# The causal mask of a self-attention, added by VectorE instead of by mask products in the score banks

**Profiler page.** How to read it: one execution, slowest core, us unless ns; L and a number is a source line. 1 busy time by engine, 2 the same in 40 slices (tenths; PEclk the granted TensorE clock), 3 DMA queues, 4 the chain that set the end, 5 groups by cost and what they waited for, 6 DMA issues and landing times. The chain is left out here.

```text
span 3238.3 us, 49887 instructions
## 1 busy us (share of the span) xinstructions
PE 2707.3 (84%) x15652; PEld 1846.4 (57%) x15653; DVE 1524.2 (47%) x3191; ACT 1168.4 (36%) x4437; POOL 842.2 (26%) x921
## 2 busy tenths in 40 slices
PE   2889879989889979999999988989881599999980
PEld 1555544545468867777777664444460366666650
DVE  3555656666643334454444556777752122222213
ACT  0444436565642224433333435656540011111110
POOL 1343433333322202221112222323225200000017
PEclk9889889999999989999999999999975799999995
DMA  7000000000000010000000003000031100100005
GB/s 270 1 0 0 0 20 11 19 11 17 3 1 0 0 30 1 0 0 0 0 0 0 0 3 140 7 15 7 7 105 68 55 32 29 32 32 32 32 27 152
DMA packets 71644, 93.83 MB, mean 29 GB/s; under 512 B 15905, under 2 KB 59553, under 8 KB 71073
## 3 DMA queue, kind: packets, MB, share of 16 engines
q1 hardware_dynamic: 59808, 58.47, 5.6%
q0 software_dynamic: 11776, 34.62, 3.0%
HBM read 61.60 MB, written 31.46 MB: 29 GB/s over the span
## 5 line engine op out<-in xcount | busy, mean ns | idle before, releaser
L635 ACT ACTIVATE l1a_probs<-l1a_score,l1a_negmax 128x144 f32<-128x144 f32 x512 | 187.2, 383 | 337.0 <-DVE l1a_negmax L768 337.0
L1343 PE MATMUL tile_h<-moe_w,tile_rowsT 128*128 x576 | 268.2, 609 | 2.3 <-DVE tile_rowsT L1409 0.6
L1397 ACT ACTIVATE tile_hid<-tile_h 128x512 f32<-128x512 f32 x144 | 86.0, 597 | 504.0 <-PE tile_h L1343 504.0
L1365 PE MATMUL tile_y<-moe_w,tile_hidT 128*128 x1152 | 260.5, 379 | 0.6 <-DVE tile_hidT L1417 0.6
L1365 PEld LDWEIGHTS tile_y<-moe_w,tile_hidT 128*128 128x128 f32 x1152 | 219.0, 190 | 60.6 <-issue 34.8
L1423 DVE COPY tile_res<-tile_y 128x256 f32<-128x256 f32 x72 | 30.6, 425 | 449.4 <-PE tile_y L1365 449.4
L635 ACT ACTIVATE l0x_probs<-l0x_score,l0x_negmax 128x128 f32<-128x128 f32 x512 | 180.5, 375 | 91.7 <-DVE l0x_negmax L768 91.5
L635 ACT ACTIVATE l1x_probs<-l1x_score,l1x_negmax 128x128 f32<-128x128 f32 x512 | 180.5, 374 | 91.7 <-DVE l1x_negmax L768 91.7
L387 POOL TENSOR_TENSOR l1x_probs<-l1x_probs,l1x_rinv 128x512 f32<-128x512 f32 x128 | 133.1, 1040 | 300.0 <-DVE l1x_rinv L782 300.0
L387 POOL TENSOR_TENSOR l0x_probs<-l0x_probs,l0x_rinv 128x512 f32<-128x512 f32 x128 | 132.4, 1040 | 282.6 <-DVE l0x_rinv L784 282.6
L385 POOL TENSOR_TENSOR l1a_mem_probs<-l1a_probs,l1a_rinv 128x64 f32<-128x64 f32 x128 | 37.4, 292 | 616.4 <-DVE l1a_rinv L784 616.1
(11 more groups left out here) (287 smaller groups left out, 6713.7 us busy)
## 6 DMA issues: line engine op xcount, KB each, us to landing
moe_rows_in<-zero SPq DMA_DIRECT2D x9, 1024.0 KB, 10.6
tile_rows<-moe_rows_in SPq DMA_DIRECT2D x72, 128.0 KB, 2.0
moe_rows_out<-tile_res POOLq DMA_DIRECT2D x72, 128.0 KB, 2.2
moe_w<-in_moe_w POOLq DMA_DIRECT2D x8, 1024.0 KB, 15.2
moe_w<-in_moe_w SPq DMA_DIRECT2D x8, 1024.0 KB, 12.2
x_res<-in_x SPq DMA_DIRECT2D x2, 2048.0 KB, 11.3
l0x_ctx<-in_ctx SPq DMA_DIRECT2D x8, 512.0 KB, 3.6
l1x_ctx<-in_ctx SPq DMA_DIRECT2D x8, 512.0 KB, 3.5
```

Source lines behind the costliest of these rows:

```text
L635: nc.scalar.activation(probs[:, s % held, n, :], score[s % ring][:, n, 0:keys], ACT.Exp, bias=negmax[:, s % held, n:n + 1], accum_out=rsum ...
L1343: mm = nc.tensor.matmul(h_ps[half][:], rowsT[:, k % 2, c, :], w1[:, c, bass.ds(e * HID + half * 512, 512)], start=(c == 0), stop=(c == DC ...
L1365: mm = nc.tensor.matmul(y_ps[:], hidT[:, f, :], w2[:, f, bass.ds(e * D, D)], start=(f == 0), stop=(f == FC - 1))
L1397: nc.scalar.activation(hid[:, half * 512:(half + 1) * 512], h_ps[half][:], ACT.Silu).then_inc(h_ready, 1)
```

**Old kernel.**

| what | value |
|---|---|
| median of 3 runs | 3238.21 us (3234.02 to 3240.44) |
| the profiled execution, its own time | 3240.04 us |
| its span in the profile | 3238.3 us |
| TensorE matmul busy | 2707.3 us, 84% |
| VectorE busy | 1524.2 us, 47% |
| ScalarE busy | 1168.4 us, 36% |
| GpSimd busy | 842.2 us, 26% |
| first and last start of score products in the stage | 1215.2 and 1921.7 us |

**Task.**

```python
k = jnp.concatenate([pmk, k], axis=3)
v = jnp.concatenate([pmv, v], axis=3)
sim = jnp.einsum('bwhid,bwhjd->bwhij', q, k) * scale
qi = jnp.arange(SEG)[:, None]
kj = jnp.arange(SEG + P)[None, :] - P
mask = (kj < 0) | (qi >= kj)
sim = jnp.where(mask, sim, -jnp.inf)
attn = jax.nn.softmax(sim, axis=-1)
out = jnp.einsum('bwhij,bwhjd->bwhid', attn, v)
```

**Patch.** The mask is stored in float32 instead of bfloat16 and is no longer multiplied into the score tile with an identity matrix. VectorE adds it to the scores on the way to the probabilities' buffer in SBUF, takes the maximum from there, and ScalarE's exponentials read and write that buffer. A score tile is free when the addition is done.

```diff
@@ free
-                eng.wait_ge(probs_ready, (g * units - ring + t.bank(tag) // score_banks + 1) * UH)
+                last = g * units - ring + t.bank(tag) // score_banks + 1
+                if memory:
+                    eng.wait_ge(masked_ready, last)
+                else:
+                    eng.wait_ge(probs_ready, last * UH)
@@ scores
                 if s >= ring:
-                    pe.wait_ge(probs_ready, (g * units + s - ring + 1) * UH)
+                    if memory:
+                        pe.wait_ge(masked_ready, g * units + s - ring + 1)
+                    else:
+                        pe.wait_ge(probs_ready, (g * units + s - ring + 1) * UH)
...
-                if memory:
-                    for n in (0, 2):
-                        nc.tensor.matmul(bank[:, n:n + 2, 0:keys], core.ident16[:], w["causal"][:].unsqueeze(1).broadcast_to([P, 2, keys]),
-                                         start=True, stop=False)
...
-                                          start=rotary, stop=rotary or n % 2 == 1)
+                                          start=True, stop=True)
@@ exponentials
-                    nc.scalar.activation(probs[:, s % held, n, :], score[s % ring][:, n, 0:keys], ACT.Exp,
+                    src = probs[:, s % held, n, :] if memory else score[s % ring][:, n, 0:keys]
+                    nc.scalar.activation(probs[:, s % held, n, :], src, ACT.Exp,
@@ maxima
-                nc.vector.tensor_reduce(negmax[:, s % held, :], score[s % ring][:, :, 0:keys], AX.X, ALU.max, negate=True).then_inc(max_ready, 1)
+                src = score[s % ring][:, :, 0:keys]
+                if memory:
+                    if s >= held:
+                        dve.wait_ge(pT_full, g * units + s - held + 1)
+                    nc.vector.tensor_tensor(probs[:, s % held, :, :], src, w["causal"][:].unsqueeze(1).broadcast_to([P, UH, keys]), ALU.add).then_inc(masked_ready, 1)
+                    dve.wait_ge(masked_ready, g * units + s + 1)
+                    src = probs[:, s % held, :, :]
+                nc.vector.tensor_reduce(negmax[:, s % held, :], src, AX.X, ALU.max, negate=True).then_inc(max_ready, 1)
```

More of the change, by code:

```diff
@@ L261, in attention_block @@
         max_ready = sem("max_ready")
+        if memory:
+            masked_ready = sem("masked_ready")
         probs_ready = sem("probs_ready")
@@ L1501, in program @@
                   late=dict(v=(d["w3v"], "q"), o=(d["w3o"], "k")), gain=load(l1a, "gain3", [P, DC]), shift=None,
-                  causal=load(l1a, "causal", [P, 16 + P], BF16), mem_k=d["mem_k"], mem_v=load(l1a, "mem_v", [P, 8, P]))
+                  causal=load(l1a, "causal", [P, 16 + P]), mem_k=d["mem_k"], mem_v=load(l1a, "mem_v", [P, 8, P]))
         early = ctx.enter_context(ExitStack())
@@ L1624, in constants @@
     causal[:, 16:][row[:, None] < row[None, :]] = NEG_PAIR
-    c["causal"] = causal.astype(mybir.dt.np(BF16))
+    c["causal"] = causal
     c["before"] = (row[:, None] < row[None, :]).astype(np.float32)
```

**Forecast.** TensorE was taken to pace the stage before, VectorE after: 7 us more per group less about 1.4 us for the earlier bank, some 5.5 us, 44 us over eight groups, giving 3282 us, range 3205 to 3325 us.

**Outcome.** Change in run time: +2.2%.

The changed kernel took 3305.27 us (median of 4 runs, 3299.08 to 3318.0) beside 3236.76 us: ratio 1.0216, 95% interval 1.0181 to 1.0251, so about 68 us slower. The profiled execution was the slowest of the four (3318.0 us).

A forecast was written before the change was run, and what follows sets the result against it.

The forecast's parts named there:

- TensorE sets the pace: In the changed stage before the change: the first group's 16 score units start within 42.4 us, 2.83 us apart.
- the mask products are worth up to 45 us: On TensorE: 0.35 us per unit, 5.6 us a group, 45 us over eight groups, if TensorE remains the pacemaker.
- VectorE's pass takes 0.75 us, 97 us in all: The added VectorE pass over 128x576 in each unit: estimated 0.75 us, 97 us for 128 units.
- VectorE has not enough time among the scores for the addition: Last twelve units of a group: VectorE work 35 us, with gaps about 41 us, where they take 34 us now.
- VectorE is empty for some 3 us behind each output projection: Next unit's scores follow 4.6 us of projection weight loads on TensorE; VectorE lacks work perhaps 3 us, twice.
- TensorE will wait at the transposes: VectorE becomes the engine TensorE waits for, at the transposes of the probabilities; no size given for these waits.
- The 5.5 us lost in a group: Net loss per group after the earlier bank's return: some 5.5 us, 44 us over eight groups.
- 7 us among the scores: Last twelve units of a group: about 41 us where they take 34 us now, 7 us more.
- 1.4 us for the earlier bank: Start of a group: score bank freed after the addition, not the exponentials, returns about 1.4 us.

**Why the prediction was right in direction and short in size.**

The main cause: VectorE's addition stands between a unit's scores and its exponentials, on a chain VectorE - ScalarE - VectorE that paces the units between the output projections, and costs about 73 us with the mask products still in place; what it replaces was worth 5 us. The forecast was 44 us slower, the measurement 68 us (ratio 1.0216, 1.0181 to 1.0251).

- **That TensorE sets the pace, and the mask products are worth up to 45 us, failed.** With the products left out and no mask at all the kernel took 3233.83 us beside 3239.06 us, and two units without a projection took 4.91 us, as before. The 45 us were read from distances between starts on an engine that looked 92% busy among the first group's scores (39.72 of 43 us); the products were made while the next thing TensorE needed was still on its way. The Trainium skill, "Perfetto Trace Analysis", section "Identifying the Most-Contended Engine", says that TensorE's matmul busy share is not a good measure of how near it is to its limit, and names the busy share of its weight loads as a better one. By that rule there was room on TensorE, and the trace agrees: its weight loads filled 28.77 of those 43 us, and taking the products away moved the end by 5 us.
- **That VectorE's pass takes 0.75 us, 97 us in all, held**: 0.751 us each, 96.1 us.
- **That VectorE has not enough time among the scores for the addition was half the reason.** An equal number of additions over as many elements, put behind the maximum in the old kernel, cost 31 us at 0.793 us each. Ahead of the exponentials the addition costs more than twice that. ScalarE makes its rounded cast of the window output behind the exponentials, and VectorE's next low-part subtraction (what the cast left off) waits for that cast: a turn of two units went from 4.91 to 6.49 us.
- **That VectorE is empty for some 3 us behind each output projection held in size (3.23 us in the first group), but not as a consequence of the change**: it was 3.87 us before. Filling it, by scores ahead of the projection, gave 43 us in the changed kernel and 17 us in the old one.
- **That TensorE will wait at the transposes held**: its waits for VectorE's copies went from 24.5 to 84.7 us.
- **The 5.5 us lost in a group was the mis-sized term.** It was made of 7 us among the scores less 1.4 us for the earlier bank, with nothing behind the last score. Measured over the eight groups, the scores took 7.5 us more on average (42.2 to 49.7 us), and the stretch from there to the next group's scores 2.3 us more (52.7 to 54.9 us); in the first group the transposes there waited 3.2 us for VectorE's copies in place of 1.6 us. Eight times the one and seven times the other come to 76 us, as much as the next stage began later in the profiled run. The 1.4 us did not come back: in the first group the third unit's scores did start earlier (1.61 us behind the first in place of 3.56 us), but the first low-part subtraction started 15.66 us behind the first score in place of 13.93 us.

That 7 us among the scores came so near to 7.5 us is in part luck. It was added up from VectorE's passes and from gaps that were there before the change, and not from the turn of the loop that set the pace.

A lower granted clock of TensorE went along with the waits, 0.90 in the stage in place of 0.97, but was not the main cause: with the products put back it was 0.95 and the kernel took 3312.05 us.

**What to carry to other kernels.**

An engine's busy share does not by itself say that it paces, nor that another has room: follow one turn of the loop across the engines and ask which queue the next step stands in. Work moved to an idler engine can be cheap behind the result that others wait for and dear ahead of it; here 128 additions over 128x576 cost 31 us in the one place and 73 us in the other, with the changes that belong to them. Before counting the gain of removed work, look for the wait that will take its place.

**What the runs showed of the hardware.**

Exponentials that read SBUF, in place, took longer than those that read PSUM: starts 0.40 us apart in place of 0.36 us, on 144 columns, with the sum read out between them. The Trainium skill, "Perfetto Trace Analysis", section "Optimizing Scalar/DVE Operations", gives ScalarE an access overhead of about 93 ns on SBUF and 51 ns on PSUM; the trace agrees with that difference.

TensorE's granted clock was lower in the changed kernel, where TensorE waits more: over the first group's scores 0.86 in place of 0.96. A unit's eight score products took 1.33 us from 1216.89 us on, where the granted clock was 0.50 (1217 to 1222 us, the level of 1.2 GHz), and 0.76 us from 1229.21 us on, where it was 1.00 (1228 to 1230 us, 2.4 GHz).
